# Moving VectorE's scaling, adding and combining to other lags, with the softmax maxima in a tanh bank

## What was changed

Only numbers and one buffer change. TensorE weighs and projects in nearly the same slots as before; VectorE scales six or seven slots after TensorE has weighed, and adds six slots after TensorE has projected. ScalarE's third to eighth tanh, and VectorE's combines, move so that each pair of them lies six slots apart (the first pair eight). The maxima, which lay in the bank of the weighed sums (for the last unit in `stat`), now lie in the first of the two banks that the tanh results used; a combine has read that bank before. The load of the next unit's values starts three slots later, and in the tail TensorE opens the feed-forward pass five slots later.

```diff
-READ_HIGH, READ_MIDDLE, READ_LOW, READ_BOND, WEIGHTS, SEND = -7, 0, 4, (7, 8), 25, 50
-TANH, COMBINE = (8, 9, 13, 14, 17, 18, 21, 22), (16, 17, 19, 20, 23, 24, 26, 28)
-MAXIMUM, SHIFT, EXPONENT, TOTAL = (21, 22, 29, 31), (33, 34, 35, 37), 38, (43, 45, 47, 49)
+READ_HIGH, READ_MIDDLE, READ_LOW, READ_BOND, WEIGHTS, SEND = -7, 0, 4, (7, 8), 28, 50
+TANH, COMBINE = (8, 9, 14, 15, 18, 19, 22, 23), (16, 17, 20, 21, 24, 25, 28, 29)
+MAXIMUM, SHIFT, EXPONENT, TOTAL = (22, 23, 31, 32), (33, 34, 36, 37), 38, (43, 45, 47, 49)
 TURN, TURN_OUT = [39 + h for h in range(32)], [45 + 2 * g for g in range(16)]
-WEIGH, SCALED = (74, 75, 76, 77, 82, 83, 84, 85), (79, 81, 87, 89)
-PROJECT, ADDED = (78, 80, 86, 88), (82, 84, 90, 92)
+WEIGH, SCALED = (73, 74, 75, 76, 83, 84, 85, 86), (80, 82, 91, 93)
+PROJECT, ADDED = (78, 80, 89, 91), (84, 86, 95, 97)
...
-OPEN, OPEN_SCALAR, OPEN_VECTOR, LATE_PACK = 29, 38, 38, 40
+OPEN, OPEN_SCALAR, OPEN_VECTOR, LATE_PACK = 34, 38, 38, 40
...
-        stat = sb("stat", [128, 5, W])
+        stat = sb("stat", [128, 3, W])
...
     def maxima(v):
-        return stat[:, 4, :] if v == LAST_UNIT else turn_ps[:, 1, 0:W]
+        return own_ps[v % 2][:, 0, 0:W]
 
     def low_maxima(v):
-        return stat[:, 3, :] if v == LAST_UNIT else turn_ps[:, 1, W:2 * W]
+        return own_ps[v % 2][:, 0, W:2 * W]
```

## The program it belongs to

```python
disp_win = jnp.pad(disp, pad)[:, :, idx, :]              # 64 earlier positions of each
strain = disp_win - disp[:, :, :, None, :]
fused = strain @ strain_fused_w.T + strain_fused_b
bond_feats, damage_feats = (fused[..., :BD], fused[..., BD:])
bond_logits = (gelu(bond_feats + pos_feat) @ bond_out_w.T)[..., 0]
damage = jax.nn.sigmoid((gelu(damage_feats) @ damage_out_w.T)[..., 0] + damage_out_b)
logits = bond_logits - damage * 10.0
weights = jax.nn.softmax(jnp.where(cmask, logits, -jnp.inf), axis=-1)
out = jnp.einsum('bhtw,bhtwd->bhtd', weights, val_win)
return out.transpose(0, 2, 1, 3).reshape(Bx, Tx, Cx) @ c_proj_w.T
```

## Where the time went without the edit

| | |
|---|---|
| time, median of 3 runs | 1561.92 us (1561.73 to 1562.26) |
| the profiled execution's own time | 1558.7 us |
| its span | 1556.9 us |
| busy, TensorE matmul | 1144.7 us, 74% |
| busy, VectorE | 1210.0 us, 78% |
| busy, ScalarE | 1150.3 us, 74% |
| busy, GpSimd | 1153.9 us, 74% |
| mean granted clock of TensorE | 0.877 |

### Its profile

One profiled execution on the slowest core, in us unless ns is written; L12 is line 12 of the kernel. 1 busy time (PEld: TensorE's weight loads), 2 busy tenths in 40 slices (PEclk: granted clock), 3 DMA queues, 4 the chain that ended last, 5 costly groups with the idle time before them and its releaser, 6 DMA issues. The chain is left out here.

```text
span 1556.9 us, 20952 instructions
## 1 busy us (share of the span) xinstructions
PE 1144.7 (74%) x7974; PEld 460.3 (30%) x7974; DVE 1210.0 (78%) x1385; ACT 1150.3 (74%) x865; POOL 1153.9 (74%) x606
## 2 busy tenths in 40 slices
PE   6778766966696588669666966886684798665498
PEld 3222101321132123213211321232132575222275
DVE  6676778969896988789698969887986553799744
ACT  3887999979996999799889979997992213434143
POOL 7998999998898989889988989898880101556310
PEclk9998978989798889979997989899797898877599
DMA  2342721341143226114411431261243000000001
GB/s 79 55 71 52 151 54 28 83 95 43 32 96 78 48 47 133 36 35 99 106 40 32 95 82 44 40 144 35 56 91 82 3 6 0 0 1 0 1 1 54
DMA packets 191604, 86.76 MB, mean 56 GB/s; under 512 B 177552, under 2 KB 178576, under 8 KB 188688
## 3 DMA queue, kind: packets, MB, share of 16 engines
q1 hardware_dynamic: 191504, 85.42, 24.8%
HBM read 45.26 MB, written 40.11 MB: 55 GB/s over the span
## 5 line engine op out<-in xcount | busy, mean ns | idle before, releaser
L740 POOL TENSOR_TENSOR diff<-table 128x976 f32<-128x976 f32 (+15 forms) x512 | 1033.8, 2063 | 101.9 <-PE psum L516 92.5
L592 ACT ACTIVATE diff<-diff,posb 128x1952 f32<-128x1952 f32 (+15 forms) x512 | 933.3, 1902 | 19.4 <-DVE diff L698 18.4
L516 PE MATMUL psum<-diff,outw 128*32 128x512 f32 (+15 forms) x4096 | 580.4, 644 | 234.0 <-ACT diff L592 233.7
L698 DVE TENSOR_TENSOR diff<-table,psum 128x976 f32<-128x976 f32 (+15 forms) x512 | 578.6, 1151 | 44.5 <-PE psum L516 44.4
L516 PEld LDWEIGHTS psum<-diff,outw 128*32 128x32 f32 x4096 | 85.0, 113 | 443.6 <-ACT diff L592 416.9
L310 POOL TENSOR_TENSOR diff<-diff,weights 128x4 f32<-128x4 f32 x28 | 33.2, 1190 | 194.5 <-DVE diff L305 194.5
L439 PE MATMUL psum<-weights,band 128*128 128x128 f32 x512 | 134.9, 358 | 30.1 <-DVE side L646 28.6
L439 PEld LDWEIGHTS psum<-weights,band 128*128 128x128 f32 x512 | 96.4, 237 | 202.7 <-issue 148.5
L646 DVE COPY side<-psum 128x512 f32<-128x512 f32 x128 | 86.9, 683 | 11.3 <-PE psum L439 11.3
L607 DVE COPY stage<-psum 128x512 f32<-128x512 f32 x128 | 87.7, 685 | 10.0 <-PE psum L516 10.0
L327 ACT COPY diff<-psum 128x512 f32<-128x512 f32 x28 | 16.4, 586 | 100.5 <-PE psum L322 100.5
(11 more groups left out here) (121 smaller groups left out, 1169.9 us busy)
## 6 DMA issues: line engine op xcount, KB each, us to landing
logit_scratch<-stage SPq DMA_DIRECT2D x512, 64.0 KB, 2.0
band<-logit_scratch SPq DMA_DIRECT2D x64, 256.0 KB, 5.2
table<-logit_scratch SPq DMA_DIRECT2D x32, 192.0 KB, 3.9
value_scratch<-side SPq DMA_DIRECT2D x64, 64.0 KB, 2.0
residual<-logit_scratch SPq DMA_DIRECT2D x16, 256.0 KB, 4.8
value<-value_scratch SPq DMA_DIRECT2D x8, 512.0 KB, 3.6
xn<-logit_scratch SPq DMA_DIRECT2D x16, 256.0 KB, 4.7
residual<-xT SPq DMA_DIRECT2D x2, 1024.0 KB, 7.7
```

Of the source, the lines that this page charges most:

```text
L516: mm = pe.matmul(logit_ps[32 * b:32 * b + 32, q % 2, t0:], outw[:, d, :], diff[:, (SLOTS * u + s) % RING, b, t0:], start=False, stop=(d == ...
L592: act.activation(v, v, ACT.Gelu, bias=posb[:, s:s + 1]).then_inc(gelu_done, 1)
L698: dve.tensor_tensor(diff[:, n % RING, 0:nb, t0:], table[:, u % 2, 0:nb, PAD + t0 - s:TP - s], own_ps[u % 2][:, :, t0:], ALU.subtract).then ...
L740: pool.tensor_tensor(diff[:, n % RING, nb:, t0:], table[:, u % 2, nb:, PAD + t0 - s:TP - s], table[:, u % 2, nb:, PAD + t0:], ALU.subtract ...
```

## A guess before measuring

The prediction took GpSimd to set the pace where the change acts, losing time waiting for TensorE's reductions. Its sum was 1562 - 34 (tanh-stretch gaps) - 13 (gap behind the exponential) + 4 (VectorE's crowding) = 1519 us, range 1498 to 1541.

## Timing with the edit

Run time went down by 4.6%.

| | before | after |
|---|---|---|
| time, median | 1562.09 us (1561.73 to 1562.73, 4 runs) | 1490.72 us (1482.29 to 1494.52, 4 runs) |
| the profiled execution: time, span | 1558.7 us, 1556.9 us | 1482.29 us, 1480.5 us |
| busy, VectorE | 1210.0 us, 78% | 1210.0 us, 82% |
| busy, ScalarE | 1150.3 us, 74% | 1149.2 us, 78% |
| busy, GpSimd | 1153.9 us, 74% | 1153.0 us, 78% |

The kernel became faster: the ratio is 0.9535, with a 95% interval of 0.9494 to 0.9576, or 71 us by the medians. The work of the three engines is the same to about 1 us, so the gain is waiting that went away. The profiled execution after is the fastest of its four.

A forecast was written before the change was run, and what follows sets the result against it.

The forecast's parts named there:

- Three engines wait in a circle: GpSimd, TensorE, ScalarE and VectorE waits: three engines wait in a circle, 12 us in each of six units; the change opens it.
- gaps of GpSimd in the stretch of the tanhs: GpSimd, stretch of the tanhs: three gaps of 1.94, 1.56 and 2.17 us should go, 34 us over six units.
- The gap behind the exponential: GpSimd, behind the exponential: the 4.46 us gap remains in part as ScalarE comes less late; half is taken, 13 us.
- VectorE's adds, maxima and shifts crowd before the exponential: VectorE, lags 31 to 37: maxima, adds and shifts now crowd there, charged 4 us in all.
- The tail gives nothing: Tail of the last unit: it nearly keeps its order and is given nothing.
- The strongest way to end slower: VectorE's crowd delays the exponential about 4 us a unit, circle closed through projection and adding: about 1580 us; slower 0.04.

## Review

### Why the kernel became 71 us faster, and where the forecast of 43 us fell short

**The main cause.** In the kernel before, VectorE scaled the weighed sums of one unit four slots after TensorE had them in its queue, though the ring of six buffers let VectorE run up to six slots ahead. So VectorE, which works its queue in order, arrived too early, stood (88.5 us from 100 to 1180 us, for sums and projections together), and the combines of the next unit stood behind it in the queue. ScalarE's tanh waited for those combines (75.1 us), the gelus behind the tanh waited with it, and TensorE, which needs the gelus, came still later with the sums. With scaling and adding six or seven slots behind and the tanhs and combines in their old slots, VectorE's stands in the units were gone and a unit fell from 143.3 to 133.1 us; with the tanhs and combines moved as well it takes 132.3 us. Moving the tanhs and combines alone gave 140.1 us, moving the maxima's bank alone 143.4 us. The later scaling and adding is thus worth 10.2 of the 11.0 us of a unit, or 7.8 us when it comes second. TensorE's own slots for weighing and projecting moved along with it, by up to three; what they do by themselves no run shows. The granted clock isn't the cause: with the tanhs and combines moved alone it was lower in the units (0.85 to 0.89) than in the kernel before (0.89 to 0.90), and the units were shorter all the same. That queues are strict is also what the Trainium skill says ("Perfetto Trace Analysis", section "Per-engine timelines": VectorE, ScalarE and GpSimd are strict FIFO). The trace agrees: a combine whose tanh had ended at 611.98 us began at 628.47 us, as soon as the scaling ahead of it, 3.62 us late, let it.

**The forecast, step by step.**

- *Three engines wait in a circle, and moving VectorE's reads six slots behind TensorE opens it.* Right, as told above.
- *Only that part of the circle counts that shows as gaps of GpSimd in the stretch of the tanhs: three gaps, 5.7 us a unit, 34 us.* The place was right, the sum was short: a unit has five or six such gaps, and over six units all of them came to 41.3 us. All went.
- *The gap behind the exponential stays by half, 13 us gained.* This is the term that was mis-sized most. GpSimd's gaps from the exponential to the next tanhs came to 45.9 us before and 20.7 us after: 25.2 us. The gap itself fell from 4.46 to 0.26 us.
- *VectorE's adds, maxima and shifts crowd before the exponential and cost 4 us.* It did not show: ScalarE's waits for VectorE's differences went from 18.4 to 14.0 us.
- *The tail gives nothing.* In the profiled runs the lead was 70.0 us at the end of GpSimd's differences, 71.9 us at the end of TensorE's last projection, and 76.4 us at the end of the span. The last 4.5 us came with TensorE's clock, not with the change (see the last section).
- *The strongest way to end slower: 4 us more in each unit, about 1580 us.* It did not come. Added up over six units it would have been 24 us, or 1586 us.

The gaps of GpSimd sum up to the result: 41.3 + 25.2 us in the units, and 3.2 us more in the first unit, where the diff changes nothing. Those gaps were 4.6 us before and 1.4 us after, and 3.5 us in another kernel with the same first unit, so the 3.2 us aren't credited to the change. Together they are the 69.8 us by which GpSimd's wait fell.

**The step that failed** is the half of the gap behind the exponential that was kept back, with no row behind the half. The forecast let ScalarE still come late to the exponential, and it does not. How late it comes can be read from the traces, in the units from the third on: as the time from the end of GpSimd's difference to the start of ScalarE's gelu, for the last gelu ahead of the exponential.

| kernel | ScalarE late, us | GpSimd's gap behind the exponential, us |
|---|---|---|
| before | 4.3 to 4.4 | 4.5 |
| tanhs and combines moved alone | 4.2 | 4.3 |
| changed, with copies of a tanh added to ScalarE | 3.7 to 3.9 | 3.8 to 4.0 |
| scaling and adding moved alone | 1.2 to 1.3 | 1.3 to 1.4 |
| changed, with scaling and adding one slot earlier | 0.8 to 0.9 | 1.0 to 1.1 |
| changed | 0.1 to 0.3 | 0.2 to 0.5 |

The gap is the lateness and 0.1 to 0.2 us more in every one of them. So the exponential, which takes 6.3 us with its two table loads, uses up the ring's reserve, and lateness shows behind it in full.

The lateness before was VectorE's, as the lines of ScalarE's last gelus ahead of the exponential and of VectorE's last difference for them show:

```profile
678.53 3.66 ACT L592 ACTIVATE diff<-diff,posb 128x1904 f32<-128x1904 f32 x2 [0.29 <-DVE diff L698]
```

```profile
679.02 1.13 DVE L698 TENSOR_TENSOR diff<-table,psum 128x952 f32<-128x952 f32 x1
```

VectorE finished that difference at 680.15 us, 4.2 us after GpSimd had finished its own for the same slot. From its last stand before (0.83 us, up to 656.65 us) it had worked without a pause, so what it was late it stayed late. In the changed kernel it finished the same difference between 0.5 us ahead of GpSimd and 0.3 us behind.

Behind both short terms lies a view of ScalarE as an engine with reserve, whose stands reach the end only in part. In a unit of 143.4 us GpSimd was busy 129.2 us and ScalarE 127.9 us. With 5.75 us of extra work on ScalarE in each of seven units the unit grew by 5.8 us, 2.3 us of it where the work was added and 3.7 us behind the exponential. ScalarE's stands in front of the tanhs fell from 12.2 to 1.4 us a unit, by 10.8 us, and the unit by 11.0 us. The forecast had that number: 12 us in each of six units, at full length, is 72 us. That the nearly equal busy times are the reason is argued and not shown, and small stands weren't paid in full: with scaling and adding moved alone ScalarE stood 1.6 us a unit longer than with the whole change, and the unit was 0.8 us longer.

### What to carry to other kernels

In a loop of in-order queues, put an instruction that reads another engine's result as many slots behind as the ring lets its engine run ahead; then the ring's own wait covers it, and no stand in front of it holds up the unrelated work behind. (Here six slots are just short of a guarantee, since the weighing stands behind the reduction of its slot in TensorE's queue and takes 1.1 us; no stand showed all the same.) When two engines are busy for nearly the same time in a loop, first try a long stand of either at its full length, even where the ring hides it on the spot: look for the rest at the next place where the ring runs short, here the exponential. Compare the busy time of all engines in one period of the loop before you call one of them the bottleneck and the others free.

### What the runs showed of the hardware

The changed kernel's four runs lie 12 us apart, and that is not the change: the four of the kernel before in the table lie 1 us apart, but seven others, taken beside the experiments on one chip, lie 12 us apart too (1550.73 us at a granted clock of 0.882, 1562.98 us at 0.874). The changed kernel's runs go, but for one pair 1.3 us apart, with TensorE's granted clock: 0.907 for 1482.29 us, 0.900 for 1491.38, 0.897 for 1490.07, 0.891 for 1494.52. The stretch behind TensorE's last projection shows it best, since the change moves next to nothing there; before, after, and with the maxima's bank moved alone (columns as in the stretches above):

```profile
1265.96:1556.90 290.94, 218.60 (x693) 129.85 (x692) 193.28 (x265) 109.85 (x220) 94.42 (x74) 0.82 0.02 8
```

```profile
1194.03:1480.50 286.47, 214.55 (x692) 127.64 (x692) 193.73 (x265) 109.84 (x220) 94.00 (x74) 0.86 0.02 8
```

```profile
1273.30:1560.20 286.90, 214.42 (x693) 128.58 (x692) 193.18 (x265) 109.71 (x220) 94.01 (x74) 0.84 0.02 8
```

The same work took 290.94 us at a granted clock of 0.82 and 286.47 us at 0.86, and a kernel with the old order took 286.90 us at 0.84, so the 4.5 us aren't the change's. The means are mixtures of 1.2 GHz (0.5) and 2.4 GHz (1.0). A difference of a few us between kernels of this length is therefore not read from single runs, and the length of a unit is the better measure.

The exponential's switch of tables was cheaper than one could fear. ScalarE's timeline after:

```profile
641.39 3.71 ACT L592 ACTIVATE diff<-diff,posb 128x1904 f32<-128x1904 f32 x2 [0.16 <-POOL diff L740]
645.12 1.28 ACT L578 ACT_TABLE_LOAD   x1
646.41 3.71 ACT L578 ACTIVATE band<-band 128x2048 f32<-128x2048 f32 x2
```

The load begins 0.02 us behind the gelu's end and the exponential 0.01 us behind the load's, so a switch costs 1.3 us here. The Trainium skill ("ScalarE: Activation LUTs", section "What ACT_TABLE_LOAD costs") gives 1283 ns for the load, which the trace agrees with (1.28 us), and a drain of about 1380 ns with it, which this trace doesn't show.
